# Softplus behind four copies on ScalarE, and output products issued in fours

### What is the reference?

```python
h = tok(x, ...)                        # 8 x 256 x 512 float32, an S4D kernel
h = h + attn(layernorm(h))             # the state-space layer below
h = h + ffn(layernorm(h))              # 32 experts, 6 of them per token, and a shared one

def attn(x):                           # 16 heads, state 64, head 64, chunks of 64 positions
    inp, res = split(x @ w_in.T)       # inp is called X
    params = (x @ w_param.T).reshape(b, l, 16, 129)
    dt = softplus(params[..., 0]); a = exp(-dt)
    B, C = params[..., 1:65], params[..., 65:]
    # for each head and chunk; cs = cumsum(log a), L = exp(cs_i - cs_j) for i >= j
    scores  = (C @ B.T) * L
    y_diag  = scores @ X
    states  = einsum('j,jd,jh->dh', exp(cs[-1] - cs), B, X)
    S       = exp(cs[-1]) * S_prev + states             # from chunk to chunk
    y_inter = einsum('id,dh,i->ih', C, S_prev, exp(cs))
    return ((y_diag + y_inter) * silu(res)) @ w_out.T
```

### Which lines change?

On ScalarE all four copies of B and X come first, then the wait for the input of softplus, and softplus. On TensorE `outputs` takes two `c` at a time: the four products first, then the two state terms one after the other; `out_half` puts the two state terms into opposite halves. The products themselves, their operands and their places stay as they were.

```diff
             def main(g, tail):
                 ms = Steps(act, ma_step, 1)
                 ms.start(g)
-                copy_bx(g, 0)
-
+                for k in range(4):
+                    copy_bx(g, k)
                 act.wait_ge(dtin_ready, g + 1)
                 ms.link(act.activation(dr[:, 2, :], dr[:, 1, :], ACT.Exp))
                 act.activation(dr[:, 2, :], dr[:, 2, :], ACT.Ln, bias=1.0).then_inc(sp_ready, 1)
                 ms.end()
-                for k in range(1, 4):
-                    copy_bx(g, k)
...
-                    for c in range(4 * b, 4 * b + 4):
-                        pe.matmul(dst(c, 1), xp[:, 2 * c + 1, :], rd[:, 2 * c + 1, :], start=True, stop=False)
-                        pe.matmul(dst(c, 0), xp[:, 2 * c, :], rd[:, 2 * c, :], start=True, stop=True)
-                        mm = pe.matmul(dst(c, 1), st[:, c, :], ct_ck[:, c, 1, :], start=False, stop=True)
+                    for c2 in range(4 * b, 4 * b + 4, 2):
+                        for hh in range(2):
+                            for c in (c2, c2 + 1):
+                                pe.matmul(dst(c, hh), xp[:, 2 * c + hh, :], rd[:, 2 * c + hh, :], start=True, stop=(hh == 0))
+                        for c in (c2, c2 + 1):
+                            mm = pe.matmul(dst(c, 1), st[:, c, :], ct_ck[:, c, 1, :], start=False, stop=True)
                     mm.then_inc(y_done, 1)
```

### What did one profiled run look like?

The page is one execution under the profiler, slowest core; times in us unless marked ns, Lnnn a source line. Parts: engine busy times, 40 slices in busy tenths (PEclk is TensorE's granted clock), DMA queues, the critical chain, the costliest instruction groups (busy, mean ns, idle before and its releaser), DMA issues.

```text
span 1836.9 us, 35178 instructions
## 1 busy us (share of the span) xinstructions
PE 1531.3 (83%) x11154; PEld 1225.3 (67%) x11155; DVE 883.6 (48%) x2407; ACT 451.4 (25%) x1152; POOL 510.6 (28%) x545
## 2 busy tenths in 40 slices
PE   0699999999999999999999999788999899895000
PEld 0669778778778778778778779566677666664000
DVE  8544555655655655645645743522222222222675
ACT  0123123123123123123123133033334333332000
POOL 3331423423413423413413421200000000001775
PEclk9989999999999999999999999889999999998555
DMA  9200110110110110110110100435455656554886
GB/s 385 92 2 2 42 40 1 41 40 1 41 40 1 41 40 1 41 40 1 41 40 1 40 35 6 172 115 189 166 171 194 201 188 207 181 188 154 241 248 185
DMA packets 68731, 177.22 MB, mean 96 GB/s; under 512 B 10720, under 2 KB 12896, under 8 KB 63840
## 3 DMA queue, kind: packets, MB, share of 16 engines
q1 hardware_dynamic: 49312, 97.17, 15.3%
q0 software_dynamic: 19392, 79.71, 13.1%
HBM read 106.58 MB, written 70.25 MB: 96 GB/s over the span
## 4 chain that ended last, share of the span: by engine, by line
PE 54%; DVE 12%; issue 9%; DMA 8%; SPq 8%; POOL 5%; ACT 3%; DVEq 0%; POOLq 0%; ACTq 0%
PE bank L1039 18%; PE bank L1187 6%; DMA expert_results<-w_bx 5%; PE bank L1130 3%; PE bank L1088 3%; PE bank L1148 3%; DMA w_bx<-expert_rows 3%; PE bank L1260 3%; PE bank L1171 3%; PE bank L1169 3%; POOL w_bx L472 3%; PE bank L1267 3%; DVE rs L727 2%; PE bank L1025 2%; DVE var L725 2%
## 5 line engine op out<-in xcount | busy, mean ns | idle before, releaser
L1039 PE MATMUL bank<-xT,w_bx 128*128 128x128 f32 x2048 | 243.8, 282 | 31.8 <-ACT bx L502 31.8
L1039 PEld LDWEIGHTS bank<-xT,w_bx 128*128 128x128 f32 x2048 | 240.1, 198 | 34.2 <-ACT bx L502 34.2
L958 DVE COPY w_bx<-bank 128x512 f32 x108 | 74.7, 692 | 337.6 <-PE bank L1267 289.0
L433 POOL DMA_INDIRECT expert_rows<-xn,slot_now x96 | 93.0, 969 | 271.9 <-DVE macc L871 247.5
L759 DVE TENSOR_TENSOR gt<-gt,bank 128x512 f32<-128x512 f32 x32 | 22.0, 688 | 275.9 <-ACT gt L533 275.9
L1260 PEld LDWEIGHTS bank<-xT,w_bx 128*128 128x128 f32 x928 | 113.7, 195 | 47.6 <-issue 46.5
L427 POOL TENSOR_SCALAR_AFFINE_SELECT rd<-rd 128x512 f32<-128x512 f32 x64 | 41.7, 657 | 324.3 <-ACT rd L546 324.3
L1260 PE MATMUL bank<-xT,w_bx 128*128 128x128 f32 x928 | 116.8, 280 | 14.3 <-issue 13.5
L596 ACT ACTIVATE us<-bank 128x128 f32<-128x128 f32 x216 | 59.9, 277 | 276.3 <-PE bank L1260 276.3
L1260 PEld LDWEIGHTS bank<-xT,w_o 128*128 128x128 f32 x800 | 95.9, 192 | 39.5 <-issue 39.5
L1025 PE MATMUL bank<-ident,xn 128*128 128x128 f32 x564 | 88.3, 281 | 38.8 <-DVE xn L729 18.8
(11 more groups left out here) (255 smaller groups left out, 2619.3 us busy)
## 6 DMA issues: line engine op xcount, KB each, us to landing
w_bx<-expert_rows SPq DMA_DIRECT2D x112, 256.0 KB, 2.7
expert_results<-w_bx SPq DMA_DIRECT2D x108, 256.0 KB, 2.0
w_bx<-in_experts POOLq DMA_DIRECT2D x14, 1024.0 KB, 6.1
w_o<-in_experts POOLq DMA_DIRECT2D x14, 1024.0 KB, 5.7
expert_rows<-x2T SPq DMA_DIRECT2D x32, 256.0 KB, 2.7
w_bx<-in_w_bx SPq DMA_DIRECT2D x1, 4096.0 KB, 13.8
h_and_shared<-h SPq DMA_DIRECT2D x16, 256.0 KB, 2.5
w_c<-in_w_c SPq DMA_DIRECT2D x1, 2048.0 KB, 18.2
```

Of the source, the lines that this page charges most:

```text
L433: pool.indirect_dma_start(out=lists, out_offset=bass.IndirectOffsetOnAxis(ap=slot_now[:, k:k + 1], axis=0), in_=xn2[:, :], in_offset=None) ...
L958: dve.tensor_copy(y_ring[:, slot_of(tile)], bank[3][:, :]).then_inc(y_ready, 1)
L1039: mm = pe.matmul(dst[:, P * m:P * m + P], w[:, k, cols + P * m:cols + P * m + P], xT[:, k, :], start=(k == 0), stop=(k == KT - 1))
```

### How long did it take before?

| | |
|---|---|
| time, median of 3 runs | 1843.82 us (1840.12 to 1846.09) |
| the profiled execution: its time, its span | 1838.58 us, 1836.9 us |
| TensorE (PE): busy, share of the span | 1531.3 us, 83% |
| VectorE (DVE) | 883.6 us, 48% |
| GpSimd (POOL) | 510.6 us, 28% |
| ScalarE (ACT) | 451.4 us, 25% |
| mean granted clock of TensorE, of full speed | 0.941 |

### What was predicted before the run?

TensorE sets the pace in the loop over tiles. The sum 31.8 + 1.5 + 1.4, about 34 us, less a little for waits that move, gives 1811 us, range 1803 to 1821 us, with a 0.93 chance of faster.

### Faster or slower?

The edit saved 1.7% of the run time.

The changed kernel takes 1811.8 us (median of 4 runs, 1810.81 to 1814.59) against 1844.02 us before, a ratio of 0.983 with a 95% interval of 0.981 to 0.985. The forecast was 1811 us. The time agrees within a microsecond, but the two traces show that the sum behind it does not: two terms were missing, of opposite sign, and they cancel in part.

What follows compares the result with a forecast made beforehand.

Steps and rivals of the forecast that it cites:

- The wait for the copy: TensorE's fourth group of B and X waits for ScalarE's second copy behind softplus; moving softplus wins 31.8 us, its delay free.
- the worth of that wait: TensorE's wait before the fourth group of B and X, priced at its whole idle time, 31.8 us over the run.
- Outputs shortened but off the path: State terms side by side shorten TensorE's `outputs` by 1.4 us per tile, but the projection out waits for VectorE's gate product.
- the further 3 us that were forecast: Second half's gain in the sum: 1.5 us over the tiles and 1.4 us more in the last tile.
- the 1.5 us over the tiles: At the projection out, at most 0.1 us per tile of the shorter `outputs` comes through, 1.5 us in all.
- the 1.4 us in the last tile: Shorter `outputs` wins 1.4 us more in the last tile, where VectorE has no next layernorm to do.
- The size of the saving: In `outputs`, eight state terms side by side instead of alone at 0.35 us each take 1.4 us less per tile.
- a new idle time was taken to be free: TensorE, finished earlier, would wait for VectorE before the projection out; at most 0.1 us per tile gained, no loss counted.
- The feared way out: In `outputs`, half order 0, 1, 1, 0 stops products pairing: 3 us per tile, 47 us in all, 1859 us; slower: chance 0.03.

### Why was the prediction right, and why its sum was not?

**The main cause.** The kernel got 32 us faster because softplus no longer holds up the copies of B and X on ScalarE. With that half alone the kernel took 1796.98 us, a ratio of 0.9775, and left its loop 44.6 us earlier. The other half, the output products in fours, took part of this back: with both halves the kernel takes 1811.8 us, a ratio of 0.983, and leaves the loop 28.8 us earlier. That is 15 us by the medians and the traces, some 10 us by the ratios.

**The wait for the copy: right.** The prediction took off the whole idle time of TensorE ahead of the last group of B and X, 31.8 us, and held that a later softplus costs nothing, since VectorE uses it behind other work. The idle time is 0.0 us after, and softplus ends 1.7 us ahead of its use.

**The step that failed first: the worth of that wait.** The prediction priced the wait at its idle time. The matmuls behind it were slow too: in 5 of 13 tiles the last group took 5.47 us instead of 3.84 us, at a granted clock of 0.70 over its first 2.6 us (1.00, or 2.4 GHz, before the wait, and for a part of the stretch 0.50, or 1.2 GHz, behind it). That is some 8 us; breaking the groups in two cost 0.26 us in each of the 13 tiles besides. With the wait gone, the projections of B and X are busy for 232.7 to 233.2 us where it was 243.8 us, some 11 us more won. The row of the profile had this in it: a mean of 282 ns where the groups of C and of the gate, of the same shape, have 275 ns. The Trainium skill, page "TensorE: Matmul & The Clock Gate", section "What's actually happening", says that the clock has two states, half and full rate. The trace agrees: inside the slow stretches it reads 0.50 and then 1.00, so that 0.61 or 0.70 over a longer window is a mean over the two.

**Outputs shortened but off the path: right for the wait, wrong for what it brings along.** The prediction said that the gate product on VectorE ends when it did, so that TensorE would finish early and wait there, and next to nothing of the gain comes through. So it is: with the products in fours alone, `outputs` was 2 us shorter in each tile, TensorE waited 27.7 us for the gate product, and from the second projection out to the fifteenth it was 903.3 us as before; 1838.64 us, ratio 0.999 (0.9967 to 1.0013). Of the further 3 us that were forecast, the 1.5 us over the tiles were not there and the 1.4 us in the last tile were (2.0 us); the times cannot resolve so little. The size of the saving (1.4 us forecast, 2.0 us measured) did not matter.

**The step that failed second: a new idle time was taken to be free.** The forecast counted the early finish as a gain of at most 0.1 us per tile. In the changed kernel 11 of 14 such waits of 1.82 us were followed by the low clock, and the projection out took 8.96 us instead of 7.26 us: 18.8 us in all. With the wait filled by two useless matmuls the clock stayed at 1.00 and the time fell to 1796.45 us, a ratio of 0.976, though VectorE, GpSimd and the DMA did the same work beside it. Neither of the two kernels without such waits, this one and the one with softplus moved alone, has a low clock between the second tile's projections and 1110 us. So what the other engines do is not the cause; the low clock needs the idle time of TensorE, though not every idle time brings it.

**What the two errors did, and luck.** The first half was forecast 11 us too low, and the second, forecast at +3 us and measured at about -14 us, some 17 us too high. By the traces that leaves 28.8 us where the sum had about 34. The medians differ by 32.2 us, so the last few microseconds of the agreement are luck on top of errors that cancel: executions of the kernel before alone spread from 1840.12 to 1846.09 us. A total that fits proves no term of its sum.

**The feared way out: not so.** That the new order of halves would keep the products from running in pairs, at 3 us per tile, did not happen: four products take 0.59 us (from 721.91 to 722.50 us), less than twice the 0.37 us of a pair before. Two state terms side by side take 0.37 us, about the 0.35 us that one took alone. The Trainium skill, page "TensorEngine Tiling (Array Packing)", section "Key Properties", says that a change of the tiling mode drains TensorE; the new order changes between products and state terms half as often, and the trace fits this in that the products got shorter as well. No run here tells this apart from other reasons.

**What stays open.** The same wait was followed by the low clock in 11 of 14 tiles of the changed kernel, in 2 of 14 when each tile was made some 1.9 us longer behind it, and in none of 14 when the softplus was left where it was. The wait and the work beside it were the same in these kernels, so when the wait falls is the likely reason; the length of the tile and the work between two waits changed along with it, and no run separates them. Which times are bad was not worked out, and the kernel with only the second half was not tried at other tile lengths.

### What carries over to other kernels?

Price a wait of TensorE by its idle time and by the matmuls behind it: compare their mean with that of the same shape elsewhere, here 282 against 275 ns, which was worth 11 us beside 31.8. Shortening TensorE's work ahead of a wait that another engine ends won nothing here in the tiles with such a wait (903.3 us from the second projection out to the fifteenth either way), and lost by the clock in the changed kernel; ask first what ends the wait, here VectorE's gate product. When a change has two parts, time each alone, even when the total is just what was forecast.

### What did the runs show of the hardware?

A wait of 1.82 us was enough for the granted clock to fall behind it, in some tiles and not in others with the same work on the other engines: it read 0.61 over the 4.37 us behind the wait that ended at 730.83 us and 1.00 behind the one that ended at 596.79 us. Making each tile some 1.9 us longer changed the count from 11 to 2 of 14. Two matmuls of no use in that wait made the kernel 15.4 us faster by the medians, some 13 us by the ratios to the kernel before.
